# Graph network on one core: left tiles staged two ahead across jobs, a 192-column product padded to 256, and the first attention weights made one block earlier

## The chip, the cores and the metric

The kernel runs on one core of one Trainium2 chip. The metric is the device time of one execution in microseconds (us), lower is better. The engines are named as in the profile: PE is TensorE, DVE is VectorE, ACT is ScalarE, POOL is GpSimd, SP is SyncE, which here only issues DMAs. Each engine works through its own queue in order and waits at semaphores. The granted clock of PE has two levels, 1.2 and 2.4 GHz; a profile gives it as a share of the full one.

## What is computed

Four graph layers over 1250 nodes of 768 features and 20000 edges, each with a residual:

```
h = relu(layernorm(x)); x = x + L0(h)   # two graph attention layers (4 heads of 192, 2 of 96), then a dense product
h = relu(layernorm(x)); x = x + L1(h)   # two graph convolutions
h = relu(layernorm(x)); x = x + L2(h)   # attention (4 heads of 256), norm, relu, + h @ Wr1; attention (1 head of 768), norm, + h1 @ Wr2
h = relu(layernorm(x)); x = x + L3(h)   # three relational convolutions with 3 edge types

def gat_conv(x, W, a_src, a_dst):       # one head
    h = x @ W
    e = leaky_relu((h @ a_src)[src] + (h @ a_dst)[dst], 0.2)
    e = exp(e - segment_max(e, dst))
    return segment_sum(e / segment_sum(e, dst)[dst] * h[src], dst)
```

## The kernel before

Nodes are cut into `NT` = 10 tiles of `P` = 125. Edges are dense matrices: `ctot[src, dst]` holds counts, `mask` what is no edge. Dense products are made by `split_products`, which is called five times. I name a call by its tag: p0 (L0's first W, 2 jobs of 384 columns, 6 blocks of 128 rows), p1 (L0's second W, one job of 192 columns, 8 blocks of 96 rows), p2 (L0's output product, 2 jobs of 384 columns, 6 blocks of 128 rows and 2 of 96), p5 (L2's first W, 4 jobs of 256 columns, 6 blocks) and p6 (L2's second layer, 6 jobs of 256 columns, 8 blocks: jobs 0 to 2 make the values `v` and their score sums, jobs 3 to 5 make the residual product, add the node features and store). `nv` is the number of `v` jobs, 3 in p6.

A job is one slice of weight columns for all ten tiles. For exactness both operands are split into a high part, rounded to the fast matmul's format, and a low part, the rest: per tile and block PE makes three matmuls (lines 1701 and 1711), low by high, high by low and high by high. The tile of the left side is split by `stage(j, t)`: ACT rounds the high part (line 1480), DVE subtracts it for the low part (line 1533), into one of two buffers, `l_hi` and `l_lo`, which are free once the product two tiles back is done. ACT and DVE empty PSUM in `take(j, t)`. Inside a job both call `stage(j, t + 2)` after `take(j, t)`; at the start of a job they call `stage(j, 0)` and `stage(j, 1)`:

```
for j, job in enumerate(jobs):
    stage(j, 0)
    ...
    stage(j, 1)
    for t in range(NT):
        take(j, t)
        if t + 2 < NT:
            stage(j, t + 2)
```

PE makes the first product of a job in `first_product` (line 1701), the others in `product` (line 1711), from the third on in a hardware loop of two tiles. POOL splits a job's weights ahead of it, in `split_w`. SP loads weights through `RAW` = 3 raw buffers, and in a job that stores it stores tile t - 1 and loads features for tile t + 2 at each step t; the first three feature tiles of a job are issued when the last store of the job before has been.

Between the tiles, `one_head` on DVE prepares the single-head attention of L2: row maxima over `mask` (line 1638, one instruction of 1250 values for each tile, at the places in `tops_at`), then the small vectors `top`, `most` and `rest`. `one_rows` on SP writes columns to DRAM as a row of 1250 single values ("scattered") and reads rows back as broadcasts: `s_row`, and `d_row`, in two halves. The block after p6 is g3, `attend_rows`. For each destination tile DVE makes `scores` (ten instructions, line 2434), ACT ten exponentials (line 2527), DVE multiplies with the counts in `weights` (line 2441), and PE sums over sources (lines 2571 and 2572). A block ends on all engines before the next begins.

Of the kernel before, what the change touches and what calls it, by code (L numbers as in the profile page):

```python
# [26 lines left out]
P = 125  # L27
NT = 10
# [21 lines left out]
HOT = 4  # L50
XS = 4
# [1107 lines left out]
class One:  # L1159

    def __init__(self, nc, k, ctx, tag, parts, s_row, scratch, e, d_row):
# [23 lines left out]
        self.d_in = sem("d_in")  # L1185

# [6 lines left out]
def split_products(nc, k, tag, blocks, jobs, relations=False, scores=None, v_bias=None, rows=None, one=None):  # L1193
# [5 lines left out]
    cw = max(j.w.shape[1] for j in jobs)  # L1199
# [8 lines left out]
    tops_at = [(nv, 7), (nv, 9)] + [(nv + 1, t) for t in (1, 2, 4, 5, 7, 8)] + [(nv + 2, t) for t in (0, 1)]  # L1208
    with ExitStack() as ctx:
# [9 lines left out]
        w_hi = sb("w_hi", [128, 2, kb, cw], F32R)  # L1219
        w_lo = sb("w_lo", [128, 2, kb, cw], F32R)  # L1220
# [30 lines left out]
        first_hi = sem("first_hi")  # L1251
        hi_made = sem("w_hi_made")
# [31 lines left out]
        with nc.Block(no_gpsimd_drain=True) as block:  # L1284
            @block.sync
            def _(sp):
# [27 lines left out]
                def one_rows(j, t):  # L1314
# [8 lines left out]
                    if (j, t) == (nv + 2, 4):  # L1323
# [4 lines left out]
                    if (j, t) == (nv + 2, 6):  # L1328
                        sp.wait_ge(one.rest_written, 16)
                        sp.dma_start(one.d_row[:, 1], one.rest_dram[0].partition_broadcast(P)).then_inc(one.d_in, 16)  # L1330
# [78 lines left out]
            def _(pool):  # L1409
                def split_w(j):  # L1410
# [62 lines left out]
            def _(act):  # L1473
# [33 lines left out]
                for j, job in enumerate(jobs):  # L1507
                    stage(j, 0)
                    if j == 0:
                        for b, (_, _, rs) in enumerate(blocks):  # L1510
                            act.wait_ge(raw_in[b % RAW], 16 * (b // RAW + 1))
                            act.copy(w_hi[0:rs, 0, b, :width(0)], w_raw[0:rs, b % RAW, :width(0)]).then_inc(first_hi, 1)
                    stage(j, 1)
                    for t in range(NT):
                        take(j, t)
                        if t + 2 < NT:
                            stage(j, t + 2)
# [5 lines left out]
            def _(dve):  # L1523
# [97 lines left out]
                def one_head(j, t):  # L1621
# [18 lines left out]
                    if (j, t) == (nv + 2, 2):  # L1640
# [7 lines left out]
                                                 ALU.subtract).then_inc(one.rest_made, 1)  # L1648

                for j, job in enumerate(jobs):  # L1650
                    stage(j, 0)
                    if j == 0:
                        for b, (_, _, rs) in enumerate(blocks):
# [3 lines left out]
                    stage(j, 1)  # L1657
# [10 lines left out]
                    for t in range(NT):  # L1668
                        take(j, t)
                        if t + 2 < NT:  # L1670
                            stage(j, t + 2)
# [11 lines left out]
            def _(pe):  # L1683
                ng = len(row_groups())
                large = flag(pe, k, tag) if aggs else None

# [7 lines left out]
                def first_product(j):  # L1694

                    m, w = NT * j, width(j)
# [8 lines left out]
                def product(j, m, u):  # L1705

                    pe.wait_ge(llo_ready, ng * m + ng)
                    w = width(j)
# [637 lines left out]
def attend_rows(nc, k, tag, v, one, bias, gain, gains, res, x_out, hi, lo):  # L2346
# [4 lines left out]
    with ExitStack() as ctx:  # L2351
# [53 lines left out]
        with nc.Block(no_gpsimd_drain=True) as block:  # L2405
# [22 lines left out]
            def _(dve):  # L2428
# [10 lines left out]
                def weights(t):  # L2439
                    dve.wait_ge(exps, 2 * (t + 1))  # L2440
# [58 lines left out]
                dve.wait_ge(one.d_in, 32)  # L2499
                scores(0)  # L2500
                scores(1)
                weights(0)
# [19 lines left out]
            def _(act):  # L2522
                def exponentials(t):
                    for b in range(NT):
                        if b % 5 == 0:
                            act.wait_ge(scored, 2 * t + b // 5 + 1)
# [23 lines left out]
                exponentials(0)  # L2550
# [13 lines left out]
            def _(pe):  # L2564
                def sums(t):
# [3 lines left out]
                    pe.wait_ge(weighed, t + 1)  # L2569
# [936 lines left out]
```

## Time and profile before

| | us |
|---|---|
| median of 3 runs | 3830.61 (3829.78 to 3834.81) |
| the profiled execution | 3828.04 |
| its span | 3826.2 |
| PE busy | 3257.8, 85% |
| mean granted clock of PE | 0.906 |

The page gives for every engine its busy time; the timeline gives instructions in order, merged where alike, with the idle time of the engine before them in brackets and who ended it; the stretches give busy time and granted clock between two times. All durations in the prediction are from the one profiled execution. Line numbers are those of the kernel before.

### The profile page before, as it was taken

What the parts mean: (1) busy time and instruction counts of PE and PEld (TensorE: products, weight loads), DVE (VectorE), ACT (ScalarE), POOL (GpSimd) and SP (SyncE); (2) the same over time, 40 slices, a digit from 0 to 9 for tenths busy, and PEclk for the clock granted to TensorE, in tenths of its full rate; (3) what the DMA queues carried; (4) which work ended last, traced back from release to release, by engine and by line L of the source; (5) the groups of instructions that cost most, each with busy time, mean ns of one, the idle gap of its engine ahead of it and who ended that gap; (6) DMA issues with size and microseconds to landing.
All of it is one profiled execution on the core that took longest, in us unless ns stands there. A gap on an engine that the chain in (4) does not pass through costs nothing. (4 is left out here: it accounts for less than half of the span.)

```text
span 3826.2 us, 54301 instructions
## 1 busy us (share of the span) xinstructions
PE 3257.8 (85%) x21324; PEld 3095.4 (81%) x21324; DVE 1708.0 (45%) x3362; ACT 1160.4 (30%) x2078; POOL 540.0 (14%) x693
## 2 busy tenths in 40 slices
PE   7756787796996769993877969999999999999898
PEld 7745776685996668883875569999999999999898
DVE  6766875753332686656666722212231212311112
ACT  3352332323443423233323511223231212312222
POOL 0001000011110451112420011011111212111110
PEclk9968895797998889995888989999999999999999
DMA  2221200132112221102232122323322322222312
GB/s 81 63 36 28 52 7 15 34 108 74 36 51 79 68 37 44 48 29 70 60 74 84 50 75 58 85 69 87 94 79 56 83 61 78 60 59 63 101 54 70
DMA packets 290385, 235.39 MB, mean 62 GB/s; under 512 B 116598, under 2 KB 276284, under 8 KB 290077
## 3 DMA queue, kind: packets, MB, share of 16 engines
q1 hardware_dynamic: 177127, 165.62, 16.2%
q10 hardware_dynamic: 112950, 65.63, 6.2%
q8 instruction: 198, 3.24, 0.4%
q14 instruction: 110, 0.90, 0.1%
HBM read 197.25 MB, written 33.96 MB: 60 GB/s over the span
## 5 line engine op out<-in xcount | busy, mean ns | idle before, releaser
L3161 PE MATMUL psum<-p_w_hi,h_lo 128*125 128x384 f32 (+1 forms) x1680 | 532.9, 317 | 43.1 <-POOL p_w_lo L2930 31.6
L3162 PE MATMUL psum<-p_w_lo,h_hi 128*125 128x384 f32 (+1 forms) x1680 | 530.7, 316 | 0.0
L3164 PE MATMUL psum<-p_w_hi,h_hi 128*125 128x384 f32 (+1 forms) x1680 | 530.2, 316 | 0.0
L3222 PE MATMUL psum<-p_c_st,p_v_lo 125*128 125x312 f32 (+1 forms) x1800 | 511.4, 310 | 15.9 <-ACT p_c_st L2989 15.9
L2306 PE MATMUL psum<-v,g_e 125*125 125x193 f32 (+4 forms) x2320 | 428.9, 345 | 100.3 <-DVE g_e L2106 100.1
L3222 PE MATMUL psum<-p_c_st,p_v_hi 125*128 125x312 f32 (+1 forms) x1800 | 509.4, 309 | 0.0
L2306 PEld LDWEIGHTS psum<-v,g_e 125*125 125x125 f32 x2320 | 387.8, 203 | 132.6 <-DVE g_e L2106 54.7
L2989 ACT CAST p_c_st<-p_c 125x624 fp32r<-125x624 uint16 (+2 forms) x450 | 285.7, 679 | 395.3 <-DMA p_c<-c_dram 216.8
L3161 PEld LDWEIGHTS psum<-p_w_hi,h_lo 128*125 128x125 f32 x1680 | 315.4, 188 | 48.7 <-POOL p_w_lo L2930 29.1
L3071 DVE TENSOR_TENSOR p_v_lo<-psum,p_v_hi 125x384 fp32r<-125x384 f32 (+1 forms) x210 | 109.0, 520 | 549.0 <-ACT p_v_hi L3005 549.0
L3222 PEld LDWEIGHTS psum<-p_c_st,p_v_lo 125*128 125x128 f32 x1800 | 338.6, 191 | 17.9 <-ACT p_c_st L2989 17.9
L3222 PEld LDWEIGHTS psum<-p_c_st,p_v_hi 125*128 125x128 f32 x1800 | 338.6, 191 | 0.1
L2928 POOL CAST p_w_hi<-p_w_raw 128x384 fp32r<-128x384 f32 (+1 forms) x212 | 99.9, 471 | 1678.6 <-PE psum L3164 585.2
L3162 PEld LDWEIGHTS psum<-p_w_lo,h_hi 128*125 128x125 f32 x1680 | 315.9, 188 | 0.0
L3164 PEld LDWEIGHTS psum<-p_w_hi,h_hi 128*125 128x125 f32 x1680 | 315.7, 188 | 0.0
L3005 ACT CAST p_v_hi<-psum 125x384 fp32r<-125x384 f32 (+1 forms) x210 | 94.3, 449 | 660.4 <-PE psum L3164 404.1
L3220 PE MATMUL psum<-p_v_lo,p_c_st 125*125 125x384 f32 (+1 forms) x900 | 270.9, 322 | 23.0 <-ACT p_c_st L2989 23.0
L3220 PE MATMUL psum<-p_v_hi,p_c_st 125*125 125x384 f32 (+1 forms) x900 | 269.7, 321 | 0.0
L1711 PE MATMUL psum<-p_w_hi,p_l_lo 128*125 128x256 f32 (+2 forms) x972 | 174.1, 324 | 64.9 <-DVE p_l_lo L1533 63.8
L1711 PEld LDWEIGHTS psum<-p_w_hi,p_l_lo 128*125 128x125 f32 (+1 forms) x972 | 151.0, 208 | 77.5 <-DVE p_l_lo L1533 77.0
L3127 DVE TENSOR_TENSOR p_tmp<-psum,p_scale 128x312 f32<-128x312 f32 (+1 forms) x130 | 62.8, 483 | 317.6 <-PE psum L3222 317.6
L2930 POOL TENSOR_TENSOR p_w_lo<-p_w_raw,p_w_hi 128x384 fp32r<-128x384 f32 (+1 forms) x212 | 192.9, 910 | 17.0
(282 smaller groups left out, 5782.2 us busy)
## 6 DMA issues: line engine op xcount, KB each, us to landing
p_c<-c_dram ACTq DMA_DIRECT2D x45, 761.7 KB
p_w_raw<-in_L_gnn_w_rel_dram SPq DMA_DIRECT2D x96, 192.0 KB
p_c<-c_dram ACTq DMA_DIRECT2D x30, 610.4 KB
p_c<-c_dram ACTq DMA_DIRECT2D x15, 766.6 KB
p_w_raw<-in_L_gnn_W_dram SPq DMA_DIRECT2D x84, 128.0 KB
c_dram<-counts SPq DMA_DIRECT2D x15, 610.4 KB
p_scale<-inv_dram SPq DMA_DIRECT2D x54, 156.0 KB, 5.3
t_rows<-x_dram SPq DMA_DIRECT2D x20, 375.0 KB
```

Of the source, the lines that this page charges most:

```text
L1711: ins = pe.matmul(ps[0:P, u, :w], l[0:rows, u, b], r[0:rows, j % 2, b, :w], start=(n == 0 and b == 0), stop=(n == 2 and b == kb - 1))
L2306: ins = pe.matmul(ps[0:P, bank, off:off + c1 - c0], w[:, t * P:(t + 1) * P], v[:, b, h, c + c0:c + c1], start=first, stop=(b == NT - 1), s ...
L2928: pool.tensor_copy(w_hi[:, slot, :w], raw).then_inc(whi_made, 1)
L2930: pool.tensor_tensor(w_lo[:, slot, :w], raw, w_hi[:, slot, :w].bitcast(F32), ALU.subtract).then_inc(w_made, 1)
L2989: act.copy(c_st[:, m % CS, :, :n], src).then_inc(c_made, 1)
L3005: act.copy(v_hi[:, t, :w], prod).then_inc(vhi_made, 1)
L3071: dve.tensor_tensor(v_lo[:, t, :w], prod, high, ALU.subtract).then_inc(vlo_made, 1)
L3161: pe.matmul(prod, lo[:, b, cols], w_hi[:, slot, :w], start=(b == 0), stop=False)
L3162: pe.matmul(prod, hi[:, b, cols], w_lo[:, slot, :w], start=False, stop=False)
L3164: ins = pe.matmul(prod, hi[:, b, cols], w_hi[:, slot, :w], start=False, stop=end)
L3220: return pe.matmul(ps[0:P, 2 + u % UB, :w], counts_at[:, off:off + size], v[:, b, :w], start=start, stop=stop, skip_group_check=True)
L3222: return pe.matmul(ps[:, 2 + u % UB, :n], v[:, b, off:off + size], counts_at[:, :n], start=start, stop=stop, skip_group_check=True)
```

## The change

1. The left tiles of a job's first two tiles are split at the end of the job before: after `take(j, 8)` and `take(j, 9)`, ACT and DVE call `stage(j + 1, 0)` and `stage(j + 1, 1)`. This holds for all ten places where a job follows a job.
2. If the first job is narrower than `FULL` = 256, the weight buffers are 256 wide, POOL fills the columns from 192 on with zeros, PE waits for that, and every matmul of the block takes 256 columns. Only p1 is such a block. What is read from PSUM is as before.
3. In p6 the row maxima stand earlier in the order, the small vectors come in job 4 instead of job 5, the scattered row of `rest` is issued in SP's last step of job 4, and DVE and ACT make the scores, exponentials and weights of g3's tile 0 in job 5. g3's first tile is left out of `scores`, `exponentials` and `weights` there.

```diff
+FULL = 256
 def split_products(...):
-    cw = max(j.w.shape[1] for j in jobs)
+    cw = max(FULL, max(j.w.shape[1] for j in jobs))
+    narrow = jobs[0].w.shape[1] if jobs[0].w.shape[1] < FULL else None
-    tops_at = [(nv, 7), (nv, 9)] + [(nv + 1, t) for t in (1, 2, 4, 5, 7, 8)] + [(nv + 2, t) for t in (0, 1)]
+    tops_at = [(nv, t) for t in (7, 8, 9)] + [(nv + 1, t) for t in range(7)]
...
-                    if (j, t) == (nv + 2, 4):
+                    if (j, t) == (nv + 1, 9):
                         sp.wait_ge(one.rest_made, 1)
                         sp.dma_start(scattered(one.rest_dram[0]), one.rest[:],
                                      allow_slow_non_contiguous=True).then_inc(one.rest_written, 16)
                         sp.dma_start(one.d_row[:, 0], one.wide_dram[0].partition_broadcast(P)).then_inc(one.d_in, 16)
-                    if (j, t) == (nv + 2, 6):
+                    if (j, t) == (nv + 2, 2):
                         sp.wait_ge(one.rest_written, 16)
                         sp.dma_start(one.d_row[:, 1], one.rest_dram[0].partition_broadcast(P)).then_inc(one.d_in, 16)
...
             def _(pool):
+                if narrow:
+                    pool.memset(w_hi[:, 0, :, narrow:].bitcast(F32), 0.0).then_inc(padded, 1)
+                    pool.memset(w_lo[:, 0, :, narrow:].bitcast(F32), 0.0).then_inc(padded, 1)
...
                 for j, job in enumerate(jobs):
-                    stage(j, 0)
                     if j == 0:
+                        stage(0, 0)
...
-                    stage(j, 1)
+                        stage(0, 1)
                     for t in range(NT):
                         take(j, t)
-                        if t + 2 < NT:
-                            stage(j, t + 2)
+                        if NT * j + t + 2 < NT * nj:
+                            stage(*divmod(NT * j + t + 2, NT))
+                    if one is not None and j == nj - 1:
+                        for b in range(NT):
+                            act.wait_ge(one.scored, 1 + b // 5)
+                            ins = act.activation(one.e[:, 0, b], one.e[:, 0, b], ACT.Exp, bias=one.cols[:, 0, b:b + 1])
+                        ins.then_inc(one.exps, 1)
...
-                    if (j, t) == (nv + 2, 2):
+                    if (j, t) == (nv + 1, 8):
                         dve.wait_ge(one.topped, NT)
...
+                    if (j, t) in ((nv + 2, 5), (nv + 2, 6)):
+                        dve.wait_ge(one.d_in, 32)
+                        some = range(5 * (t - 5), 5 * (t - 4))
+                        for b in some:
+                            ins = dve.scalar_tensor_tensor(one.e[:, 0, b], one.d_row[:, 0, 0:P], one.s_less[:, b:b + 1],
+                                                           one.d_row[:, 1, 0:P], ALU.max, ALU.add)
+                        ins.then_inc(one.scored, 1)
+                    if (j, t) == (nv + 2, 8):
+                        dve.wait_ge(one.exps, 1)
+                        dve.scalar_tensor_tensor(one.e[:, 0], one.e[:, 0], 1.0, k.ctot[:, :, 0:P], ALU.min, ALU.mult)
...
+                if narrow:
+                    pe.wait_ge(padded, 2)
...
-                    w = width(j)
+                    w = max(FULL, width(j))
 def attend_rows(...):
-                dve.wait_ge(one.d_in, 32)
-                scores(0)
                 scores(1)
-                weights(0)
...
-                exponentials(0)
                 exponentials(1)
...
-                    pe.wait_ge(weighed, t + 1)
+                    if t:
+                        pe.wait_ge(weighed, t)
```

How this moves instructions, at three places. ACT where p6 goes from job 0 to job 1, before (COPY empties PSUM, CAST rounds a left tile):

```order
L1480 CAST p_l_hi<-h_t 128x1000
L1494 COPY v<-psum 125x256
L1480 CAST p_l_hi<-h_t 128x1000
L1494 COPY v<-psum 125x256 x2
L1480 CAST p_l_hi<-h_t 128x1000 x2
L1494 COPY v<-psum 125x256
L1480 CAST p_l_hi<-h_t 128x1000
L1494 COPY v<-psum 125x256
L1480 CAST p_l_hi<-h_t 128x1000
```

and now:

```order
L1503 COPY v<-psum 125x256
L1489 CAST p_l_hi<-h_t 128x1000
L1503 COPY v<-psum 125x256
L1489 CAST p_l_hi<-h_t 128x1000
L1503 COPY v<-psum 125x256
```

Both tiles of the new job are rounded one and two copies earlier, each behind its own copy; the low parts on DVE move in the same way.

DVE from job 4 to job 5 of p6, before (L1638 is a row maximum, its second row reads the result out; L1583 and L1550 empty and finish a tile; L1533 is the low part of a left tile):

```order
L1550 TENSOR_TENSOR p_fin<-p_acc,p_xin 125x256
L1533 TENSOR_TENSOR p_l_lo<-h_t,p_l_hi 128x1000
L1638 ISA v,o_top<-mask,v 125x1250
L1638 ISA o_top 125x1
L1583 TENSOR_TENSOR p_acc<-psum,p_bias 125x256
L1550 TENSOR_TENSOR p_fin<-p_acc,p_xin 125x256
L1638 ISA v,o_top<-mask,v 125x1250
L1638 ISA o_top 125x1
L1583 TENSOR_TENSOR p_acc<-psum,p_bias 125x256
L1550 TENSOR_TENSOR p_fin<-p_acc,p_xin 125x256
L1533 TENSOR_TENSOR p_l_lo<-h_t,p_l_hi 128x1000 x2
L1663 TENSOR_TENSOR p_bias<-p_bias,p_bias_more 125x256
```

and now:

```order
L1547 TENSOR_TENSOR p_l_lo<-h_t,p_l_hi 128x1000
L1597 TENSOR_TENSOR p_acc<-psum,p_bias 125x256
L1564 TENSOR_TENSOR p_fin<-p_acc,p_xin 125x256
L1547 TENSOR_TENSOR p_l_lo<-h_t,p_l_hi 128x1000
L1656 TENSOR_TENSOR o_top<-o_top,o_cols 125x10
L1658 SCALAR_TENSOR_TENSOR o_most<-o_top 125x10
L1661 SCALAR_TENSOR_TENSOR o_rest<-o_cols,o_most 125x10
L1597 TENSOR_TENSOR p_acc<-psum,p_bias 125x256
L1564 TENSOR_TENSOR p_fin<-p_acc,p_xin 125x256
L1547 TENSOR_TENSOR p_l_lo<-h_t,p_l_hi 128x1000
L1687 TENSOR_TENSOR p_bias<-p_bias,p_bias_more 125x256
L1597 TENSOR_TENSOR p_acc<-psum,p_bias 125x256
```

The maximum of tile 8 and its neighbours are gone from here to earlier tiles, the low parts stand one behind each finished tile, and the small vectors with `o_rest` stand in job 4.

SP where the scattered row is issued, before (all of it is in job 5; `res_dram<-p_fin` stores a tile, `p_xin<-x_dram` loads features, `mask<-` is the broadcast into `d_row`, whose memory the profile calls `mask`):

```order
L1396 DMA res_dram<-p_fin 125x256
L1388 DMA p_xin<-x_dram 125x256
L1396 DMA res_dram<-p_fin 125x256
L1388 DMA p_xin<-x_dram 125x256
L1325 DMA o_rest_dram<-o_rest 125x10x1
L1327 DMA mask<-o_wide_dram 125x1250
L1396 DMA res_dram<-p_fin 125x256
L1388 DMA p_xin<-x_dram 125x256
L1396 DMA res_dram<-p_fin 125x256
L1388 DMA p_xin<-x_dram 125x256
L1330 DMA mask<-o_rest_dram 125x1250
L1396 DMA res_dram<-p_fin 125x256
```

and now (the rows before L1408 are job 4's, L1408 is its last store, the rest is job 5):

```order
L1401 DMA res_dram<-p_fin 125x256
L1393 DMA p_xin<-x_dram 125x256
L1401 DMA res_dram<-p_fin 125x256 x2
L1330 DMA o_rest_dram<-o_rest 125x10x1
L1332 DMA mask<-o_wide_dram 125x1250
L1408 DMA res_dram<-p_fin 125x256
L1393 DMA p_xin<-x_dram 125x256 x3
L1401 DMA res_dram<-p_fin 125x256
L1393 DMA p_xin<-x_dram 125x256
L1401 DMA res_dram<-p_fin 125x256
L1393 DMA p_xin<-x_dram 125x256
L1335 DMA mask<-o_rest_dram 125x1250
```

The scattered row and the broadcast behind it now stand ahead of job 4's last store and of the first three feature tiles of job 5.

## Rows read from the trace of the kernel before

**Rows 1.** Timeline of PE in p6: start us, length us, what, count.
```profile
1850.58 1.21 PE L1711 MATMUL psum<-p_w_hi,p_l_lo 128*125 128x256 f32 x8
...
1856.40 1.20 PE L1711 MATMUL psum<-p_w_hi,p_l_lo 128*125 128x256 f32 x8
```

**Rows 2.** PE by line: count | busy us, mean ns | idle before, releasers.
```profile
L1701 PE MATMUL psum<-p_w_hi,p_l_lo 128*125 128x256 f32 x72 | 28.4, 394 | 38.4 <-issue 25.2 <-DVE p_w_lo L1655 13.2
...
L1701 PE MATMUL psum<-p_w_hi,p_l_lo 128*125 128x384 f32 x24 | 11.9, 495 | 16.2 <-DVE p_w_lo L1655 10.9 <-issue 5.2
```

**Rows 3.** Timelines of DVE and PE where job 3 of p6 begins.
```profile
1932.16 0.08 DVE L1567 DVE_READ_ACCUMULATOR2_ANT parts<- 125x1 f32 x1
...
1933.64 0.55 PE L1701 MATMUL psum<-p_w_hi,p_l_lo 128*125 128x256 f32 x1 [3.15 <-issue]
```

**Rows 4.** Stretches: length, PE busy (count), granted clock, DMA share, GB/s.
```profile
314.65:319.43 4.78, 4.78 (x19) 0.64 0.02 3
829.00:868.00 39.00, 38.05 (x217) 1.00 0.29 83
1330.19:1332.39 2.20, 2.20 (x18) 1.00 0.32 132
1371.68:1375.65 3.97, 3.97 (x19) 0.50 0.32 102
1865.52:1869.70 4.18, 4.18 (x24) 0.67 0.21 62
```

**Rows 5.** p1: its stretch, first and last PE row of 27, one DVE row.
```profile
592.00:638.00 46.00, 45.34 (x216) 0.50 0.00 1
...
592.66 1.99 PE L1711 MATMUL psum<-p_w_hi,p_l_lo 96*125 96x192 f32 x8 [0.84 <-DVE p_l_lo L1533]
...
636.45 1.88 PE L1711 MATMUL psum<-p_w_hi,p_l_hi 96*125 96x192 f32 x8
...
599.39 1.20 DVE L1533 TENSOR_TENSOR p_l_lo<-y_t,p_l_hi 96x1000 fp32r<-96x1000 f32 x1 [0.19 <-ACT p_l_hi L1480]
```

**Rows 6.** Timelines of DVE and PE, p5 from job 2 to 3.
```profile
1365.80 0.08 DVE L1567 DVE_READ_ACCUMULATOR2_ANT parts<- 125x1 f32 x1
...
1370.64 1.78 DVE L1533 TENSOR_TENSOR p_l_lo<-h_t,p_l_hi 128x750 fp32r<-128x750 f32 x2
...
1375.65 1.39 PE L1711 MATMUL psum<-p_w_hi,p_l_lo 128*125 128x256 f32 x6
```

**Rows 7.** Timelines of PE, SP and DVE, p6 from job 3 to 4.
```profile
1982.20 0.55 PE L1701 MATMUL psum<-p_w_hi,p_l_lo 128*125 128x256 f32 x1 [3.51 <-issue]
...
1991.45 1.21 PE L1711 MATMUL psum<-p_w_hi,p_l_lo 128*125 128x256 f32 x8 [0.84 <-DVE p_l_lo L1533]
...
1982.35 1.40 SPq L1388 DMA_DIRECT2D p_xin<-x_dram  x3
...
1989.86 0.43 DVE L1550 TENSOR_TENSOR p_fin<-p_acc,p_xin 125x256 f32<-125x256 f32 x1 [1.68 <-DMA p_xin<-x_dram]
```

**Rows 8.** Timelines of PE, SP and DVE, p6 around job 5.
```profile
2019.43 0.35 PE L1701 MATMUL psum<-p_w_hi,p_l_lo 128*125 128x256 f32 x1 [2.13 <-issue]
...
2051.93 2.07 PE L1711 MATMUL psum<-p_w_hi,p_l_lo 128*125 128x256 f32 x8 [8.74 <-DVE p_l_lo L1533]
...
2033.46 0.38 SPq L1325 DMA_DIRECT2D o_rest_dram<-o_rest  x1
...
2040.10 6.73 SPq L1388 DMA_DIRECT2D p_xin<-x_dram  x1
...
2050.34 0.43 DVE L1550 TENSOR_TENSOR p_fin<-p_acc,p_xin 125x256 f32<-125x256 f32 x1 [9.54 <-DMA res_dram<-p_fin]
```

**Rows 9.** Timelines of ACT and PE where g3 begins.
```profile
2065.70 1.28 ACT L2527 ACT_TABLE_LOAD   x1 [21.45 <-PEq L69]
2067.17 5.90 ACT L2527 ACTIVATE mask<-mask,o_cols 125x125 f32<-125x125 f32 x20 [0.18 <-DVE mask L2434]
...
2072.54 2.04 PE L2571 MATMUL psum<-v,mask 125*125 125x512 f32 x2 [12.86 <-DVE mask L2441]
```

More of the change, by code:

```diff
@@ L1185, in __init__ @@
         self.d_in = sem("d_in")
+        self.scored = sem("scored")
+        self.exps = sem("exps")
 def scattered(row):
@@ L1218, in split_products @@
         w_raw = sb("w_raw", [128, RAW, cw], F32)
-        w_hi = sb("w_hi", [128, 2, kb, cw], F32R)
-        w_lo = sb("w_lo", [128, 2, kb, cw], F32R)
+        w_hi = sb("w_hi", [128, min(2, nj), kb, cw], F32R)
+        w_lo = sb("w_lo", [128, min(2, nj), kb, cw], F32R)
         l_hi = sb("l_hi", [128, 2, kb, P], F32R)
@@ L1251, in split_products @@
         first_hi = sem("first_hi")
+        padded = sem("padded")
         hi_made = sem("w_hi_made")
@@ L1648, in one_head @@
                                                  ALU.subtract).then_inc(one.rest_made, 1)
+                    if (j, t) in ((nv + 2, 5), (nv + 2, 6)):
[8 more added lines that the diff above has]
+                        dve.scalar_tensor_tensor(one.e[:, 0], one.e[:, 0], 1.0, k.ctot[:, :, 0:P], ALU.min, ALU.mult)
                 for j, job in enumerate(jobs):
-                    stage(j, 0)
                     if j == 0:
+                        stage(0, 0)
                         for b, (_, _, rs) in enumerate(blocks):
@@ L1656, in _ @@
                                               w_hi[0:rs, 0, b, :width(0)].bitcast(F32), ALU.subtract).then_inc(lo_made, 1)
-                    stage(j, 1)
+                        stage(0, 1)
                     if job.bias is not None:
@@ L1669, in _ @@
                         take(j, t)
-                        if t + 2 < NT:
-                            stage(j, t + 2)
+                        if NT * j + t + 2 < NT * nj:
+                            stage(*divmod(NT * j + t + 2, NT))
                         if rows is not None:
@@ L1694, in first_product @@
                 def first_product(j):
-                    m, w = NT * j, width(j)
+                    m, w = NT * j, max(FULL, width(j))
                     pe.wait_ge(llo_ready, ng * m + ng)
@@ L2439, in weights @@
                 def weights(t):
-                    dve.wait_ge(exps, 2 * (t + 1))
+                    dve.wait_ge(exps, 2 * t)
                     dve.scalar_tensor_tensor(e[:, t % ES], e[:, t % ES], 1.0, k.ctot[:, :, t * P:(t + 1) * P], ALU.min,
@@ L2525, in exponentials @@
                         if b % 5 == 0:
-                            act.wait_ge(scored, 2 * t + b // 5 + 1)
+                            act.wait_ge(scored, 2 * (t - 1) + b // 5 + 1)
                         ins = act.activation(e[:, t % ES, b], e[:, t % ES, b], ACT.Exp, bias=one.cols[:, 0, b:b + 1])
```

## The prediction, made before the changed kernel was run

> **What bounds the kernel now.** One core runs its layers one after the other, so I read the spans by stage first and then, inside the stages that the change touches, who waits for whom. The stages are p0, p1, p2, p5 and p6, all made by `split_products`, and g3, `attend_rows`. In each I look at TensorE (PE), because a job is ten tiles whose matmuls follow without a gap once it runs: two tiles of p6 start 5.82 us apart [rows 1], 2.91 us for each. What is lost lies at three kinds of place.
>
> First, at the ends of jobs. The grouped rows of the first product of a job put 25.2 and 5.2 us of idle time on "issue" [rows 2]; these are the ten boundaries between two jobs (one in p0 and p2, three in p5, five in p6). It isn't the engine's own time: in p6 ScalarE (ACT) rounds the next job's two left tiles only after it has copied out the last tile, VectorE (DVE) takes their low parts from 1932.16, 3.02 us for two, and PE starts at 1933.64, when the first is done [rows 3]. After that pause PE runs at half clock for a while: mean granted clock 0.50 to 0.71 in seven of the eight first products of part 1, 1.00 in the second of p5, whose gap is short [rows 4] (of the eight, p0, two of p5 and one of p6 stand there).
>
> Second, p1 is one job with 192 columns. PE is busy 45.34 of 46 us at a granted clock of 0.50, the 1.2 GHz level, from end to end [rows 5].
>
> Third, the hand-over from p6 to g3: PE starts g3 at 2072.54 after 12.86 us idle, since the first tile's weights are made only then [rows 9].
>
> **Part 1, left tiles two ahead across jobs.** Nothing is added: the same split runs after `take` of tiles 8 and 9, not after the job. Two tiles of lead suffice inside a job and so should across one. The ten gaps hold 30.4 us; the last two, 3.51 and 2.13 us [rows 7, 8], I treat below, which leaves 24.8. The half clock costs about the length times what the clock lacks: 4.78 x 0.36 = 1.7 in p0, as much in p2 and at the first of p5, 0 and 3.97 x 0.50 = 2.0 at its others, and 4.18 x 0.33 = 1.4 at each of three of p6 [rows 4], together 11.3. Sum 36.1 us.
>
> What is late next? In p5 the last boundary is late because DVE still has two row maxima of tile 8 to take, from 1365.80, before it reaches the split at 1370.64 [rows 6]. The split now stands ahead of them, so PE gets the first product early, but the second left tile comes after them: 1365.8 + 0.9 (split) + 3.2 (maxima) + 0.7 (dots) + 0.9 = 1371.5 against 1375.65, when the second product ran. That is 4.1 gained, not 7.5: minus 3.4. For the seven others I take off 0.2 each for a wait such as the loop has now and then: minus 1.4. In p0 a DMA of scores stops DVE later, but what starts it is moved forward with the job. **Part 1 gives 31.3 us**, between 24 (the half clock isn't won) and 37 (all of it).
>
> **Part 2, p1 at 256 columns.** Now 24 matmuls take 5.04 us (27 rows of 8 from 592.66 to 636.45, 1.68 each [rows 5]), 210 ns each. With 256 columns at the same clock, 18 matmuls of p5 took 3.97 us [rows 4], 221 ns. So padding costs 11 ns a matmul at worst, 240 x 11 ns = 2.6 us in all. What it may bring is the clock: the blocks of 256 or 384 columns start at half clock too and come to the full 2.4 GHz in their first product or two (0.64 over 4.78 us in p0 is half clock for 3.4 of them [rows 4]), and p1 with 192 columns never does. With it a tile would take what one of p6 takes, 2.91 us [rows 1], also eight blocks; ACT and DVE keep up, since the low part of a left tile begins at 599.39 and ends 1.2 later, 2.8 us after the product that frees its place (592.66 + 3 x 1.68 = 597.7 [rows 5]). The blocks have 96 rows here and 128 there; p2 has a quarter of its blocks at 96 rows and keeps 1.00 [rows 4]. The first tile ends at 592.7 [rows 5]; the second at half clock for its first 2 us and full clock then takes 3.9, the other eight 2.91 each: the stage ends at 592.7 + 3.9 + 23.3 = 619.9 against 638.1. **Part 2 gives 18.2 us**, between -2.6 and 19.5. The first product waits for its weights and stays. The two zero fills on GpSimd run while PE waits for these.
>
> Here the Trainium skill speaks against the change ("TensorE: Matmul & The Clock Gate", section "Back-to-back issue gap"): a cold matmul takes its columns over 1.2 GHz. By that 192 columns would take 160 ns and 256 columns 213, and, the rule being right, padding without a clock grant would cost 240 x 53 ns = 12.8 us. The row has 210 ns for 192 columns, so the rule doesn't hold at this width here, and I go by the row.
>
> **Part 3, p6's residual jobs and g3.** Here gains are eaten. Its jobs 3 to 5 add a residual and store. (a) From job 3 to 4 the x tiles bound the start: SyncE (SP) issues them at 1982.35, after the last store, and DVE can finish tile 0 only at 1989.86; PE's third product starts at 1991.45 [rows 7]. Running the first two products earlier doesn't move this. DVE has one split and one maximum more ahead of the last store, which makes it 0.8 later, and PE, idle in between, starts again at half clock: 1.6 more. (b) Job 4 now holds seven maxima in a row where it held six. A DVE tile with one is 0.4 (sum) + 0.4 (finish) + 1.2 (low part) + 1.5 us (maximum, as in [rows 6]) and more where it runs beside GpSimd, 3.3 to 3.8 against PE's 2.91: 0.5 more. Together job 4 ends some 3 us later. (c) The scattered row of 1250 single values is now issued at the last tile of job 4. Before, it was issued at 2033.46, in the middle of job 5, and DVE got on only at 2050.34, 16.9 us after; PE stood 8.74 us [rows 8]. Now the last store and the x tiles of job 5 come behind it. DVE can finish tile 0 some 17.5 us after the issue, and PE has two products staged: its stall is about 12 instead of 8.7 and 2.1, a loss of 1.3. Job 5 ends 4.3 later. (d) At the end DVE waits for ten exponentials of tile 0. In g3 twenty take 5.90 us and a table load 1.28 [rows 9]; so ten take 3.0 + 1.3 and hold the last tile 1.5 us, but the late stores of now are gone: p6 ends 3.8 later. (e) g3's matmuls then start at most 0.3 us after the block's start, where they came 2072.54 - 2065.70 = 6.8 us after it [rows 9]. **Part 3 gives 6.5 - 3.8 = 2.7 us**, between -5 (another such stall) and 15 (the x tiles come in time).
>
> **Sum.** 31.3 + 18.2 + 2.7 = 52.2 us off the profiled execution's 3828.0 (its span is 3826.2): 3775.8. The median of the runs is 2.6 above it, so I say 3778.
>
> **Rivals.**
> A: the clock isn't granted in p1, so that the padding doesn't do its work. For it: fewer rows, 64 columns of zeros, and that the clock stayed low for 46 us with PE 99% busy [rows 5]. Against: the row of p2 at 1.00. 3778 + 18.2 + up to 2.6 = 3796 to 3799.
> B: the pauses at boundaries are only partly the split: PE leaves a loop there, and "issue" [rows 2] is what the profile says. Half of each gap would stay, with the clock held (as after the short gap in p5 [rows 4]): 12 us less, 3790. Against: in [rows 3] PE starts at the very end of the split.
> C: the scatter is harmless where it now stands, or x tiles pass it: part 3 gives 10 to 15, 3768.
> D, slower: SP stays jammed through the whole last job. One x load held SP for 6.73 us [rows 8]; if each of ten did, in that place, 67 us come on top: 3845, slower. It decides from about nine such loads. Against: in the row's job it was one load of ten.
> E: part 3 costs, with a second stall of the kind of 8.7 us in job 5: 3787.
>
> **How the numbers follow.** Forecast 0.55, A 0.12, B 0.12, C 0.10, E 0.08, D 0.02, the rest 0.01. The range 3762 to 3799 holds forecast, A, B, C and E with their bounds. About 0.2%, 7.7 us, is what a measurement of this kernel tells from no change; every case but D is beyond it: faster 0.96, same 0.02, slower 0.02.
>
> **What would show it.** Right: no idle time of note on "issue" at eight boundaries; granted clock near 1.0 in p1 with 8 matmuls in 0.95 us; a PE stall of 10 us or more at the third product of job 5; g3's matmuls at the start of their block. Wrong: 0.50 still in p1 (A); gaps left (B); DVE not waiting for x at tile 0 of jobs 4 and 5 (C).

## The result and the profile after

The changed kernel takes 3791.69 us, the median of 4 runs (3790.86 to 3793.16), against 3830.32 (3829.78 to 3834.81): a ratio of 0.9892, 95% interval 0.988 to 0.9904, 38.6 us less. Run again later on another chip, beside its own runs of the kernel before, it had 3783.60 against 3832.98: 0.9874, interval 0.9852 to 0.9895, 49.4 us less. The prediction was 3778 in a range of 3762 to 3799, 52 us less. The time forecast was 14 us too low in the first comparison and 6 us in the second; both times lie in the range.

I cut each trace at the first matmul of every stage; the length of a stage runs to the first matmul of the next one. p6 is cut again where job 3 begins. Two profiles of the changed kernel stand side by side, since a stage varies from one execution to the next.

| stage, us | before | changed | changed again | gain forecast | gain measured |
|---|---|---|---|---|---|
| p0 | 127.6 | 123.2 | 123.8 | 4.2 | 4.4, 3.8 |
| p1 | 57.3 | 40.9 | 40.5 | 18.2 | 16.4, 16.8 |
| p2 | 105.8 | 103.9 | 101.8 | 4.0 | 1.9, 4.0 |
| p5 | 148.2 | 141.7 | 140.0 | 10.0 | 6.5, 8.2 |
| g2 and the norm to p6 | 409.7 | 411.4 | 411.6 | 0 | -1.7, -1.9 |
| p6, jobs 0 to 2 | 114.4 | 102.0 | 101.8 | 11.8 | 12.4, 12.6 |
| p6, jobs 3 to 5, to g3 | 138.9 | 136.2 | 137.0 | 3.9 | 2.7, 1.9 |
| all else | 2724.4 | 2729.9 | 2727.2 | 0 | -5.5, -2.8 |

The forecast column is the prediction's own working, with a boundary's half clock in the job that it slows. All boundaries but one did what they should. The two rows that answer to [rows 2], grouped as they are (count, busy and mean, idle before and releasers):

```profile
L1727 PE MATMUL psum<-p_w_hi,p_l_lo 128*125 128x256 f32 x72 | 23.7, 329 | 14.5 <-DVE p_w_lo L1679 13.2 <-ACT v L1503 1.1
...
L1727 PE MATMUL psum<-p_w_hi,p_l_lo 128*125 128x384 f32 x24 | 10.6, 440 | 10.9 <-DVE p_w_lo L1679 10.8
```

The 25.2 and 5.2 us on "issue" are gone; what is left is the wait of a block's first job for its weights, which was there before, and 1.1 us at one boundary of p5. In the second profile 2.51 us stand there, again put down to "issue": the last boundary of p5 keeps a gap, the others don't.

p1 has the clock. Its second and third tile (start, length, row, count) and two stretches (length, PE busy, granted clock, DMA), to be read against [rows 5]:

```profile
590.22 2.07 PE L1737 MATMUL psum<-p_w_hi,p_l_lo 96*125 96x256 f32 x8 [0.78 <-DVE p_l_lo L1547]
592.09 1.91 PE L1737 MATMUL psum<-p_w_lo,p_l_hi 96*125 96x256 f32 x8
593.79 1.91 PE L1737 MATMUL psum<-p_w_hi,p_l_hi 96*125 96x256 f32 x8
595.50 1.75 PE L1737 MATMUL psum<-p_w_hi,p_l_lo 96*125 96x256 f32 x8
...
598.98 1.11 PE L1737 MATMUL psum<-p_w_hi,p_l_lo 96*125 96x256 f32 x8
```

```profile
590.22:594.00 3.78, 3.78 (x17) 0.50 0.02 4
594.00:620.00 26.00, 25.25 (x200) 0.94 0.00 0
```

Eight matmuls take 1.70 us at half clock (592.09 to 593.79), 213 ns each. The second tile takes 5.28 us, the third 3.48, and the full clock is there.

In p5 gain is lost again, as waits between the tiles. Six of PE's rows with idle time in its jobs 1 to 3 (in brackets the idle time and who ended it), and behind them two rows of the kernel before, tiles 7 and 8 of job 2:

```profile
1284.04 0.98 PE L1737 MATMUL psum<-p_w_hi,p_l_lo 128*125 128x256 f32 x6 [0.69 <-DVE p_l_lo L1547]
...
1295.32 0.98 PE L1737 MATMUL psum<-p_w_hi,p_l_lo 128*125 128x256 f32 x6 [0.74 <-DVE p_l_lo L1547]
...
1326.03 0.97 PE L1737 MATMUL psum<-p_w_hi,p_l_lo 128*125 128x256 f32 x6 [3.87 <-DVE p_l_lo L1547]
...
1332.51 1.64 PE L1737 MATMUL psum<-p_w_hi,p_l_lo 128*125 128x256 f32 x6 [3.35 <-DVE p_l_lo L1547]
...
1342.62 0.35 PE L1727 MATMUL psum<-p_w_hi,p_l_lo 128*125 128x256 f32 x1 [1.05 <-ACT v L1503]
...
1347.53 0.69 PE L1737 MATMUL psum<-p_w_hi,p_l_lo 128*125 128x256 f32 x3 [2.56 <-DVE p_l_lo L1547]
```

```profile
1351.87 0.99 PE L1711 MATMUL psum<-p_w_hi,p_l_lo 128*125 128x256 f32 x6 [4.20 <-DVE p_l_lo L1533]
...
1357.05 1.64 PE L1711 MATMUL psum<-p_w_hi,p_l_lo 128*125 128x256 f32 x6 [1.76 <-DVE p_l_lo L1533]
```

Not all of these waits are new. Tile 7 of job 2 waited 4.20 us before and waits 3.87 now. New are 0.9 us in job 1, whose waits between tiles add up to 2.7 where they were 1.7, and 1.6 us at tile 8 of job 2, 3.35 in place of 1.76.

p6 and g3 went as argued, place by place. PE, then DVE, then SP, around the starts of jobs 3, 4, 5 and of g3, to be read against [rows 7 to 9]:

```profile
1924.85 2.07 PE L1737 MATMUL psum<-p_w_hi,p_l_lo 128*125 128x256 f32 x8 [11.20 <-DVE p_l_lo L1547]
...
1954.60 2.07 PE L1737 MATMUL psum<-p_w_hi,p_l_lo 128*125 128x256 f32 x8 [7.07 <-DVE p_l_lo L1547]
...
1999.29 2.07 PE L1737 MATMUL psum<-p_w_hi,p_l_lo 128*125 128x256 f32 x8 [10.66 <-DVE p_l_lo L1547]
...
2031.22 1.22 PE L2594 MATMUL psum<-v,mask 125*125 125x512 f32 x1 [5.72 <-POOL v L2451]
```

```profile
1953.00 0.43 DVE L1564 TENSOR_TENSOR p_fin<-p_acc,p_xin 125x256 f32<-125x256 f32 x1 [6.54 <-DMA p_xin<-x_dram]
...
1997.70 0.42 DVE L1564 TENSOR_TENSOR p_fin<-p_acc,p_xin 125x256 f32<-125x256 f32 x1 [11.39 <-DMA p_xin<-x_dram]
...
2025.04 1.46 DVE L1672 SCALAR_TENSOR_TENSOR mask<-mask,ctot 125x1250 f32<-125x1250 f32 x1 [1.66 <-ACT mask L1530]
```

```profile
1945.92 1.84 SPq L1393 DMA_DIRECT2D p_xin<-x_dram  x3
...
1982.55 0.26 SPq L1330 DMA_DIRECT2D o_rest_dram<-o_rest  x1
...
1984.83 8.04 SPq L1393 DMA_DIRECT2D p_xin<-x_dram  x3
```

Job 4's x tiles are issued at 1945.92 and DVE can finish tile 0 only at 1953.00; job 5's stand behind the scattered row of 1982.55, and DVE finishes at 1997.70. PE waits 7.07 and 10.66 us. At the end DVE waits 1.66 us for the exponentials. g3's matmuls start at 2031.22, and they are released by the block's first instructions: GpSimd's fill stands at 2031.05. They start at half clock; the kernel before does so too, for a shorter time. GpSimd's row, the first stretch of g3 now, and the same before:

```profile
2031.05 0.12 POOL L2451 MEMSET v<- 125x10 f32 x1 [59.25 <-POOLq L70]
```

```profile
2031.22:2037.00 5.78, 5.78 (x9) 0.50 0.28 102
```

```profile
2072.54:2078.00 5.46, 5.46 (x10) 0.63 0.32 112
```

### The profile page after: what moved, and what is told of

Its sections match the earlier page's. It is cut to its first block and busy times, and to the rows that moved or that the text cites. A ratio compares the mean times of both kernels' runs of the same rounds, so it can differ in the third digit from the quotient of the medians.

```text
span 3789.1 us, 54302 instructions
## 1 busy us (share of the span) xinstructions
PE 3237.3 (85%) x21324; PEld 3073.0 (81%) x21324; DVE 1711.7 (45%) x3362; ACT 1161.4 (31%) x2078; POOL 550.0 (15%) x695
## 6 DMA issues: line engine op xcount, KB each, us to landing
p_w_raw<-in_L_gnn_W_dram SPq DMA_DIRECT2D x84, 128.0 KB
```

## The experiments

Times are medians. Each group shares the runs of the kernel before on its chip: 3832.04 for the first four, 3832.98 for the next four, 3830.90 for the three behind them, 3839.18 for the last. Runs of the kernel before spread by 12 to 17 us on these chips, so I lean on the stage lengths.

**The padding alone**

```diff
-                    m, w = NT * j, width(j)
+                    m, w = NT * j, max(FULL, width(j))
```

> The kernel before with the padding alone (part 2). By the reading of the two traces the clock is granted in p1 and nothing else moves: p1 is 16.4 us shorter and the run 3814 us (3811 to 3817), granted clock of PE in p1 near 1.0. Rival: the padding only works together with the left tiles that come ahead, or costs something elsewhere (other buffer sizes): then less than 13 us.

3816.02 us, ratio 0.9958 (0.9945 to 0.9971), 16.0 less. p1 takes 40.2 us in place of 57.3, and no stage ahead of g3 gains more than 0.8 besides. The padding works by itself.

**The left tiles ahead alone**

```diff
-                        if t + 2 < NT:
-                            stage(j, t + 2)
+                        if NT * j + t + 2 < NT * nj:
+                            stage(*divmod(NT * j + t + 2, NT))
```

> The kernel before with the left tiles ahead across jobs alone (part 1). The prediction had 31.3 us for it, which would give 3799. By the reading of the two traces it is worth about 26: 4.4 in p0, 2 in p2, 6.5 in p5, 13.3 at the first three boundaries of p6, which gives 3804; its fourth and fifth boundary in p6 were counted at nothing. p5: 6 to 7 us gained if DVE sets the pace there and gives the boundaries' gain back as waits between tiles; 9 to 10 if the prediction's working holds and the loss came from elsewhere.

3804.69 us, ratio 0.993 (0.9911 to 0.995), 27.4 less. p0 gives 4.3 us, p2 3.4, p5 7.5, jobs 0 to 2 of p6 10.7; g2 loses 1.7. Jobs 3 to 5 gain nothing, although two more of their gaps are gone: 140.8, where three profiles with the order of the kernel before (itself, the padding alone, and the one without GpSimd's additions) have 138.9, 139.7 and 142.0. The x tiles set their starts, so PE waits at the third product in place of the first, 6.96 us in job 4. The profiled spans differ by 22.7 us (3826.2 and 3803.5), less than the medians.

**Both, without part 3**

```diff
-    tops_at = [(nv, t) for t in (7, 8, 9)] + [(nv + 1, t) for t in range(7)]
+    tops_at = [(nv, 7), (nv, 9)] + [(nv + 1, t) for t in (1, 2, 4, 5, 7, 8)] + [(nv + 2, t) for t in (0, 1)]
```

> Parts 1 and 2 together, part 3 left out. If the parts add up, 3830 - 26 - 16.4 = 3788, and part 3 is worth nothing or costs a little (the changed kernel has 3791.7). Rival, the prediction's: part 3 gives 2.7 us, so this one has 3794. Job 4 of p6 should then start its third product without the stall of 7.07 us, and job 5 should keep the stall of some 9 us after the scattered row.

3787.66 us, ratio 0.9885 (0.9866 to 0.9905), 44.4 less: the two parts add up (16.0 + 27.4 = 43.4). One thing that was expected didn't come: job 4's third product still waits, 6.33 us, so that stall isn't part 3's; part 1 alone has it as well. What part 3 is worth can't be read from two chips, so the kernel was run again beside the changed one, below.

**224 columns in place of 256**

```diff
-FULL = 256
+FULL = 224
```

> The changed kernel with p1's product at 224 columns in place of 256. If any wider product has the full clock: p1 as short as in the changed kernel or a little shorter, 3790 to 3792. If the clock stays at its lower level as with 192 columns, p1 is 16 us longer, 3808.

3798.48 us, ratio 0.9915 (0.9896 to 0.9934). p1 takes 57.3 us, as before. The stretch, and three rows of it:

```profile
591.00:636.00 45.00, 44.98 (x215) 0.50 0.00 0
```

```profile
592.10 1.88 PE L1737 MATMUL psum<-p_w_lo,p_l_hi 96*125 96x224 f32 x8
593.78 1.88 PE L1737 MATMUL psum<-p_w_hi,p_l_hi 96*125 96x224 f32 x8
595.46 1.88 PE L1737 MATMUL psum<-p_w_hi,p_l_lo 96*125 96x224 f32 x8
```

Clock 0.50 throughout, and 1.68 us for eight, 210 ns each, the same as with 192 columns [rows 5]. With 224 columns the padding buys nothing; with 256 all. In rival A 256 columns would have looked like this. The run as a whole is 10 us shorter than was expected for this case; its jobs 3 to 5 of p6, with part 3, take 134.1 us.

**The changed kernel again, and part 3 out, on one chip**

> The changed kernel itself, beside the next three on one chip: 3791 us, 39 below the kernel before.

> Parts 1 and 2 without part 3, beside the changed kernel. By the traces, from the start of job 3 of p6 to the first matmul of g3, part 3 is worth 6.5 us against this kernel (there 3.8 us are lost, in the changed kernel 2.7 gained): 3797. Rival: the two earlier times on two chips, 3787.7 and 3791.7, say that part 3 gives nothing or costs some us: 3787 to 3791.

3783.60 (ratio 0.9874, 0.9852 to 0.9895) and 3787.44 us (0.9887, 0.9867 to 0.9907). The difference, 3.8 us, is within these intervals, but its place shows in the traces: from job 3 to g3 the three profiles of kernels with part 1 and without part 3 have 140.4, 140.8 and 142.7 us, the four with all three parts and the changed kernel's p6 have 136.2, 137.0, 134.1 (224 columns) and 135.9 (without GpSimd's additions, below). So part 3 is worth some 5 us. Against the three profiles with the old order and without part 1 (138.9, 139.7 and 142.0) it is some 4, and the 1.9 and 2.7 of the table, taken from the first of them, are at the low end. Without part 3 PE comes to g3 like this:

```profile
2011.70 2.07 PE L1720 MATMUL psum<-p_w_hi,p_l_lo 128*125 128x256 f32 x8 [8.34 <-DVE p_l_lo L1540]
...
2032.32 1.19 PE L2580 MATMUL psum<-v,mask 125*125 125x512 f32 x1 [13.08 <-DVE mask L2450]
```

13.08 us idle, as in [rows 9], and the late stall in job 5 is back.

**The feature tiles ahead too**

```diff
-                        for t in range(XS - 1):
-                            load_x(t)
+                        if f == 0:
+                            for t in range(XS - 1):
+                                load_x(t)
```

`load_x(t)` with t of 10 and more loads the next job's tile; the one of t = 12 stands behind the last store.

> The changed kernel, and the feature tiles too are loaded ahead across jobs: tiles 0 and 1 of the next job in SP's last two steps, tile 2 behind the last store. If the x tiles are what DVE waits for at the start of jobs 4 and 5, the stall of 7.07 us at job 4 goes, and of the 10.66 us at job 5 about half, since tile 2 and the stores still stand behind the scattered row: 11 us less than the changed kernel, 3780. Rival: DVE then waits for the stores, which stand in the same queue: only job 4's stall goes, 3785.

3775.50 us, ratio 0.986 (0.9838 to 0.9882), 8.1 less than the changed kernel beside it. From job 3 to g3: 128.0 us in place of 137.0. Job 4's stall is gone. Job 5's is 8.52 us, and this is what DVE waits for there, a store:

```profile
1985.37 0.43 DVE L1568 TENSOR_TENSOR p_fin<-p_acc,p_xin 125x256 f32<-125x256 f32 x1 [9.32 <-DMA res_dram<-p_fin]
```

```profile
1969.50 0.26 SPq L1330 DMA_DIRECT2D o_rest_dram<-o_rest  x1
1969.81 4.20 SPq L1332 DMA_DIRECT2D mask<-o_wide_dram  x1
1974.05 0.34 SPq L1411 DMA_DIRECT2D res_dram<-p_fin  x1
```

The expectation had 11 us and let x tiles be the last wait in job 5; the rival had the stores, and the row is the rival's.

**The scattered rows in a queue of their own**

```diff
+                        if one is not None and (j, t) == (nv + 1, 9):
+                            act.wait_ge(one.rest_made, 1)
+                            act.dma_start(scattered(one.rest_dram[0]), one.rest[:],
+                                          allow_slow_non_contiguous=True).then_inc(one.rest_written, 16)
```

> As the run before, and the three scattered rows of p6 are issued by ACT, in its own DMA queue, so that SP's stores and feature tiles don't stand behind them. If it is the place in the queue that makes them late, the stalls of 11.20 us in job 3 and of 10.66 us in job 5 both go but for a rest: some 20 us less than the changed kernel, 3770. Rival: 1250 single values keep the DMA engines themselves busy, whatever the queue: no better than the run before, 3780 to 3785.

3773.16 us, ratio 0.9854 (0.9833 to 0.9875), which can't be told from 3775.50; 128.3 us from job 3 to g3. The time is the rival's. The stall is only cut in pieces: PE waits 7.34 us in one tile of job 3 and 2.68, 1.04 and 5.82 in job 5. But the rival's reason, that the single values keep the DMA engines busy whatever the queue, isn't what the trace shows. The 17 us of DMA from the issue of the rows in job 3, first with all in SP's queue (the run before) and then with the rows in ACT's:

```profile
DMA packets 3062, 0.56 MB, mean 33 GB/s; under 512 B 2540, under 2 KB 3061, under 8 KB 3061
```

```profile
DMA packets 3692, 1.16 MB, mean 68 GB/s; under 512 B 2582, under 2 KB 3691, under 8 KB 3691
```

So the other transfers do pass the rows. What stays is a wait of SP's own: before it broadcasts a row it waits until the row is written, and its next stores and feature tiles stand behind that wait. SP in this run, who waited for whom (in all, times, longest), in job 3 and in job 5:

```profile
SPq L1325 <- DMA o_wide_dram<-o_wide: 7.8, 1, 7.8
```

```profile
SPq L1330 <- DMA o_rest_dram<-o_rest: 6.0, 1, 6.0
```

The first row is issued at 1896.68 and SP's broadcast of it at 1914.33, 17.7 us later, as long as in the run before (17.4). The Trainium skill says in "DMA: Bandwidth & Descriptors" (section "Issuing engines are not separate DMA queues") that issuing from several engines saves only the sequencer's time. The stage agrees, 128.3 us against 128.0; the rate behind the rows doesn't, 68 GB/s against 33.

**Runs of ten values in place of single ones**

```diff
-                        sp.dma_start(scattered(one.rest_dram[0]), one.rest[:],
+                        sp.dma_start(one.rest_dram[0].rearrange("(p t) -> p t", t=NT), one.rest[:],
```

> The changed kernel; the three scattered rows of p6 are written as 125 runs of 10 values in place of 1250 single ones, so their values stand in the wrong order in DRAM (the attention of L2's second layer is therefore computed with wrong scores); size, queue and place are the same. If the single values are what holds the DMA engines, the stall of 11.20 us in job 3 of p6 goes nearly whole and the one of 10.66 us in job 5 shrinks to the 7 us of job 4, whose x tiles are only late: 13 to 15 us less than the changed kernel, 3770 to 3777. Rival: the broadcasts of 610 KB behind them hold the queue: less than 5 us.

3768.05 us, ratio 0.9839 (0.9821 to 0.9857), with the rows' values in the wrong order, so the scores are wrong; from job 3 to g3 121.0 us, 13 to 16 less than in the four profiles of the changed kernel's p6. The stall of 11.20 us becomes 2.90 and that of 10.66 becomes 6.46, where the broadcast of 610 KB still stands ahead of store and x tiles; job 4's stays (8.01). Ten microseconds of DMA, from 4.6 us behind the issue of the first row (rates in 40 slices, then packets by size), first of the changed kernel and then of this one:

```profile
GB/s 3 2 2 0 0 1 0 1 1 1 1 1 1 1 1 1 1 1 1 1 1 1 1 1 1 17 0 0 0 0 16 4 4 21 70 115 98 102 86 66
DMA packets 1763, 0.16 MB, mean 16 GB/s; under 512 B 1617, under 2 KB 1763, under 8 KB 1763
```

```profile
GB/s 197 148 168 160 98 115 119 119 115 152 139 242 193 197 139 119 130 161 125 105 164 140 100 100 200 100 100 200 100 100 200 100 100 160 140 89 126 118 118 107
DMA packets 913, 1.37 MB, mean 137 GB/s; under 512 B 56, under 2 KB 788, under 8 KB 913
```

For most of the first 7 us the changed kernel moves 0 to 3 GB/s, with 1617 packets of under 512 bytes in the window, and weights, stores and x tiles in the same queue hardly pass; with runs of ten the rate is 89 GB/s or more. Part of that is the broadcast of 610 KB, which SP can now issue 5.2 us behind the first row, where the changed kernel takes 17.6. So it is the single values that make the stall of job 3, in two ways: what stands behind them in the queue doesn't move, and SP waits long for them to be written. "DMA: Bandwidth & Descriptors" in the Trainium skill (section "Rules for kernel authors") has the rule for it: a last dimension that isn't contiguous becomes one descriptor for each element.

**p5 without GpSimd's additions, in both kernels**

```diff
-                gat("5", 4, 256, 256, columns(h_t), w["L2_W1"], w["L2_a_src1"], w["L2_a_dst1"], v, w["L2_b1"], rows=rows2)
+                gat("5", 4, 256, 256, columns(h_t), w["L2_W1"], w["L2_a_src1"], w["L2_a_dst1"], v, rows=rows2)
```

> The changed kernel without the addition of v_bias in p5 (that bias is left out of the result), so that GpSimd only splits weights there. With the next run it tests why p5 gained 6.6 to 8.9 us from its three boundaries in five traces where the prediction had 9.8. If DVE, slowed beside GpSimd, sets the pace of p5 and takes part of the gain back, p5 is shorter here and the difference to the next run is 9 to 10 us. Rival: GpSimd has no part in it: the difference stays at 7 to 8 us.

> The kernel before without the addition of v_bias in p5 (left out of the result). Serves as the base for the run before: p5 from its first matmul to the first of g2 takes 148.2 us in the kernel before and should take some us less here if DVE beside GpSimd sets the pace, the same if not.

3775.64 and 3825.36 us, one run each. p5 takes 131.8 us in place of 140.0 to 141.7, and 140.5 in place of 148.2. So GpSimd's additions cost p5 7.7 us in the kernel before and 8.3 to 9.9 in the changed one, with the same 720 matmuls on PE. The same DVE operation in job 1 of p5, in the changed kernel where GpSimd works and where it doesn't, and GpSimd's row between them:

```profile
1295.19 0.95 DVE L1581 CUSTOM_DVE_ANT_0 p_prod_row<-v,p_vecs 125x256 bf16<-125x256 f32 x1
...
1301.12 0.42 DVE L1581 CUSTOM_DVE_ANT_0 p_prod_row<-v,p_vecs 125x256 bf16<-125x256 f32 x1
```

```profile
1291.29 5.43 POOL L1456 TENSOR_TENSOR v<-v,p_shift_row 125x256 f32<-125x256 f32 x5
```

0.95 against 0.42 us. The gain between the two kernels, 8.8 us, lies between the two expectations (9 to 10, 7 to 8). It is above nine of the ten gains of kernels that have part 1 and the additions (6.5 to 8.9), by less than their spread. And these gains are counted from one profile of the kernel before with 148.2 us in p5; the run with the padding alone has the same p5 and takes 149.1, from which they would be 7.4 to 9.8. That DVE works slower beside GpSimd is shown, and that the additions cost p5 some 8 us in either kernel; that this took the 2 to 4 us missing from the forecast isn't.

**The rows turned on PE**

```diff
+                    if one is not None and j == nv:
+                        pe.wait_ge(one.cols_made, 2)
+                        pe.transpose(ps[0:NT, 4, 0:P], one.cols[:, 0], k.ident[0:P, 0:P])
+                        pe.transpose(ps[0:NT, 4, P:2 * P], one.wide[:], k.ident[0:P, 0:P]).then_inc(one.turned, 1)
...
-                        for dst, src in ((one.s_dram, one.cols[:, 0]), (one.wide_dram, one.wide[:])):
-                            sp.dma_start(scattered(dst[0]), src, allow_slow_non_contiguous=True).then_inc(one.cols_written, 16)
+                        for n, dst in enumerate((one.s_dram, one.wide_dram)):
+                            sp.dma_start(dst[0].rearrange("(t p) -> t p", p=P), one.row[:, n]).then_inc(one.cols_written, 16)
```

> The kernel with the feature tiles ahead, and the three scattered rows are turned on PE (three transposes into banks that p6 doesn't use, a copy by ACT), so that each is written as 10 runs of 125 values in the right order, and the last of them in job 5. If the single values are the cause of the long stalls, of the 11.0 us in job 3 some 2 stay and of the 8.5 us in job 5 nearly none, and two falls of the clock go: 17 us less than with the feature tiles ahead alone (3775.5), 3758, 73 below the kernel before. Rival: PE now stands at the transposes until DVE has made the columns, and DVE with the row maxima sets the pace of jobs 4 and 5 anyway: only 8 to 10 us, 3766.

3768.53 us against 3839.18, ratio 0.9808 (0.979 to 0.9826), 70.7 less than the kernel before: the fastest that computes the whole. From job 3 to g3 it takes 116.2 us, 11.8 less than the run with the feature tiles ahead; the expectation was 17 and the rival 8 to 10, so both have a part. PE at the transposes, after them in job 3, in job 4, and twice in job 5:

```profile
1900.48 0.27 PE L1781 MATMUL psum<-ident,o_cols 125*10 125x125 f32 x1 [1.48 <-DVE o_wide L1656]
...
1920.37 1.21 PE L1748 MATMUL psum<-p_w_hi,p_l_lo 128*125 128x256 f32 x8 [2.26 <-DVE p_l_lo L1558]
...
1942.90 1.21 PE L1748 MATMUL psum<-p_w_hi,p_l_lo 128*125 128x256 f32 x8 [1.49 <-DVE p_l_lo L1558]
...
1985.04 1.21 PE L1748 MATMUL psum<-p_w_hi,p_l_lo 128*125 128x256 f32 x8 [2.75 <-DVE p_l_lo L1558]
...
1992.51 1.43 PE L1748 MATMUL psum<-p_w_hi,p_l_lo 128*125 128x256 f32 x8 [3.16 <-DVE p_l_lo L1558]
```

The long stalls are gone. What is left up to the end of job 5 are waits for DVE of up to 3.2 us; behind the last of them the granted clock is 0.62 for 3.5 us.

## Why the prediction was right, and where it was off

**Part 1, the boundaries.** Right in kind: seven of the eight gaps are gone, and the eighth, p5's last, is 1.1 or 2.5 us where it was 5.56. p0, p2 and the first jobs of p6 gave what was worked out (4.2, 4.0 and 11.8 forecast; 3.8 to 4.4, 1.9 to 4.0 and 12.4 to 12.6 measured). The changed kernel's first profile is low in p2 for no reason of the change: ten other profiles with part 1 have 100.6 to 102.6 us there and it has 103.9.

The step that failed is p5's: "minus 3.4" for one boundary and 0.2 for each of the others. Its two profiles gave 6.5 and 8.2 us, and the sum had 10.0 (the text before the runs without GpSimd's additions says 9.8). I took the pace inside its jobs for PE's. DVE's counts as well, whose operations take up to some twice as long while GpSimd adds and splits, so part of what PE gains at a boundary comes back as waits at later tiles: 0.9 us in job 1 and 1.6 at tile 8 of job 2, in the rows above. At the last boundary "PE gets the first product early" failed too: DVE has its left tile only at 1342.52 (1341.58 and 0.94 for the split), and PE starts at 1342.62. The 2.56 us at the second product are the maxima that the sum had counted. Behind them the clock falls (0.57 over 3.97 us), which makes job 3 1.5 us longer in the first profile than in the second. How the 2 to 4 us divide among these isn't settled. The Trainium skill names such a coupling in "SBUF — State Buffer" (section "SBUF: two separate sides"): a DVE instruction with two inputs in SBUF and a GpSimd instruction that reads SBUF need the same pair of ports, which the first of them holds for its whole length. 0.95 against 0.42 us is in line with it.

**Part 2, the padding.** Forecast 18.2, measured 16.0 in time alone and 16.2 to 18.0 in the stage, in the ten profiles with 256 columns. The mechanism is right and rival A false. The cost of the columns was set too high, 11 ns a matmul; it is 3 (213 against 210). What was mis-sized is "the second at half clock for its first 2 us": all of the second tile ran at half clock, 5.28 us where I had 3.9, and part of the third, 3.48 where I had 2.91. These 1.9 us are the missing 1.8, but for small differences in the other tiles. When the clock rises varies: in the two profiles with 39.3 and 39.4 us for p1 it does so within the second tile.

The rule that 192 columns should take 160 ns at the lower clock ("TensorE: Matmul & The Clock Gate", section "Back-to-back issue gap", in the Trainium skill) failed again at 224, which it puts at 187 ns: the row has 210. At 256 it says 213, and the row of 1.70 us for eight agrees. The section gives this formula for a single matmul and says that in a stream the weight load sets the spacing too.

**Part 3.** The steps fell as written: job 4's x tiles hold its start (DVE at 1953.00), the row and then the x tiles hold job 5 (DVE 15.2 us after the row's issue where 17.5 stood, a stall of 10.66 us where "about 12" stood), the last exponentials hold 1.66 (1.5), g3 starts 0.17 us after its block (at most 0.3). Net 2.7 and 1.9 us, with the clock behind the boundary from job 2 to 3 in it, against 3.9. That the net is near hides two misses that cancel in part: from the first matmul of job 3 to the last of job 5 it takes 130.5 and 131.6 us where it took 126.0, so these jobs lose 4.4 and 5.6 where the sum had 2.6, and the way from there to g3 gives 7.1 and 7.5 where it had 6.5. The sum also left out that g3 stays at half clock for longer than before (0.50 over 5.78 us, 0.63 over 5.46 before): of the 41.3 us by which its first matmul comes earlier, 40.3 are left at the sixth row of its matmuls (2078.04 before, 2037.79 now). Rival C fell, since the row is not harmless, and so did D and E.

**What the sum left out.** What the sum put at 0, g2 and all else, lost 7.2 and 4.7 us in the two profiles. Two pieces have a place: g3's longer start, 1.0 us, and one in g2. There PE waits 2.4 us for a left tile, in every kernel alike; the product behind it ran at the full clock before and not now. The same stretch in the kernel before and in the changed one (length, PE busy, clock, DMA):

```profile
1576.43:1578.87 2.44, 2.44 (x19) 1.00 0.21 59
```

```profile
1548.92:1552.80 3.88, 3.88 (x19) 0.56 0.12 37
```

That is 1.4 us, and every kernel with part 1 lost 0.7 to 2.4 us in this stage. But the kernel before without GpSimd's additions also shows 0.50 in the 2.44 us behind the wait, so it isn't part 1 as such: a pause of this length may or may not cost the clock (1.00 in the kernel before and with the padding alone, 0.50 to 0.73 in the other twelve profiles), and what decides stays open. The rest is spread: from g3's first matmul to the start of the program's last, fourteen profiles lie between 1743.8 and 1753.3 us without an order by edit, 1747.3 before and 1751.4 and 1748.0 in the two of the changed kernel. The two comparisons differ by 10.8 us. The two profiles differ by 5.3 us of span, 3.3 of it here, 2.1 in p2 and 1.6 in p5, less what other stages give back; where the rest of the 10.8 comes from I can't tell, and it stays open.

## What to carry to other kernels

Before you count a gap at a job's end as gain, look who sets the pace between the gaps: if PE does, its removal comes back in full with the clock behind it (p0, p6); if another engine does, part of it may return as waits at later tiles (p5, where how much isn't settled). A narrow product that holds the clock down can be cheaper with zero columns, but try more than one width, since 224 brought nothing and 256 all. When stores or loads are late behind a small DMA, count its packets before you move it, and look for a wait of the issuing engine for that DMA: another place or queue left the stall, since SP still waited for the rows, and longer runs removed most of it.

## What the hardware showed that I had not expected

- 192 and 224 columns take the same 210 ns a matmul, and p1's clock is 0.50 with both; with 256 it rises.
- Two rows of 1250 single values, in one queue with the other transfers, keep the core's DMA at 0 to 3 GB/s for some 7 us. In a queue of their own they let these pass (68 GB/s in place of 33 over 17 us), but are written no sooner, and SP, which waits for them, stalls all the same.
- A DVE operation of 0.42 us takes 0.95 beside GpSimd's, which cost p5 some 8 to 10 us.
- The same wait of 2.4 us in g2 leaves the clock at 1.00 in two profiles and at 0.50 to 0.73 in twelve.
